# Moving the negated means of two LayerNorms from GpSimd to VectorE, and leaving out GpSimd's drains

**Profiler page.** One profiled execution on the slowest core, in us unless ns is written; L12 is line 12 of the kernel. 1 busy time (PEld: TensorE's weight loads), 2 busy tenths in 40 slices (PEclk: granted clock), 3 DMA queues, 4 the chain that ended last, 5 costly groups with the idle time before them and its releaser, 6 DMA issues.

```text
span 1745.3 us, 23992 instructions; the slowest of 8 cores (1738.7 to 1745.3 us)
## 1 busy us (share of the span) xinstructions
PE 1526.8 (87%) x7888; PEld 630.5 (36%) x7888; DVE 751.0 (43%) x1362; ACT 641.3 (37%) x1081; POOL 140.1 (8%) x188
## 2 busy tenths in 40 slices
PE   1327779999999988999999999993799999999998
PEld 0112223333333333333333333331344444444443
DVE  1415565555555555545554545421004333333333
ACT  0113545565556544555555655551220000000000
POOL 1001101110111011111101111010000000000000
PEclk9557889999999999999999999997899999999999
DMA  8851112111221131222121211148534445334421
GB/s 146 159 94 52 58 37 91 68 73 62 87 83 73 61 109 61 73 79 92 61 74 68 103 61 73 49 133 152 173 130 147 169 174 184 113 132 169 169 73 61
DMA packets 35638, 175.73 MB, mean 101 GB/s; under 512 B 3984, under 2 KB 4000, under 8 KB 33088
## 3 DMA queue, kind: packets, MB, share of 16 engines
q1 hardware_dynamic: 32400, 117.98, 18.7%
q0 software_dynamic: 3120, 56.22, 13.4%
HBM read 129.61 MB, written 67.11 MB: 113 GB/s over the span
## 4 chain that ended last, share of the span: by engine, by line
PE 69%; issue 12%; DVE 9%; ACTq 4%; ACT 3%; DVEq 2%; POOL 0%; DMA 0%; POOLq 0%
PE FB L437 16%; PE YS L497 13%; PE SS L497 13%; PE DQ L353 6%; PE DK L343 4%; PE YS L395 4%; PE SS L376 3%; PE DQ L414 3%; ACTq L507 3%; PE DQ L437 2%; PE YS L400 2%; DVE sb_qn L639 2%; DVE sb_xr L701 1%; ACT sb_E L532 1%; PE DK L414 1%
## 5 line engine op out<-in xcount | busy, mean ns | idle before, releaser
L437 PE MATMUL FB<-sb_ln3T,sb_w 128*128 128x512 bf16 x1856 | 440.7, 380 | 4.9 <-DVE sb_ln3T L707 1.6
L532 ACT ACTIVATE sb_E<-SS 128x1024 bf16<-128x1024 f32 x280 | 285.3, 1019 | 118.2 <-PE SS L376 117.9
L548 ACT ACTIVATE sb_hst<-FB,sb_b1f 128x512 bf16<-128x512 f32 x232 | 159.3, 687 | 292.9 <-PE FB L437 278.8
L437 PEld LDWEIGHTS FB<-sb_ln3T,sb_w 128*128 128x128 bf16 x1856 | 173.8, 98 | 210.5 <-issue 23.1
L506 ACT ACTIVATE sb_st<-sb_st,sb_epsc 128x1 f32<-128x1 f32 x128 | 36.9, 288 | 441.1 <-DVE sb_st L777 425.7
L395 PE MATMUL YS<-sb_E,sb_VR 128*64 128x512 bf16 x560 | 115.8, 409 | 15.2 <-DVE sb_yT L679 15.0
L353 PE MATMUL DQ<-sb_wq,sb_lnT 128*128 128x512 bf16 x512 | 123.0, 385 | 0.0
L669 DVE TENSOR_TENSOR sb_E<-sb_E,sb_masks 128x1024 bf16<-128x1024 bf16 x112 | 77.0, 687 | 105.7 <-ACT sb_E L532 103.6
L629 DVE TENSOR_REDUCE sb_st<-sb_sq 128x8 f32<-128x512 bf16 (+1 forms) x96 | 57.0, 593 | 145.3 <-ACT sb_sq L519 145.1
L376 PE MATMUL SS<-sb_qT,sb_KT 64*128 64x512 bf16 x560 | 111.7, 395 | 7.6 <-ACT sb_E L532 7.6
L497 PE MATMUL SS<-sb_w,sb_hb 128*128 128x512 bf16 x512 | 111.8, 379 | 0.0
(11 more groups left out here) (78 smaller groups left out, 1552.8 us busy)
## 6 DMA issues: line engine op xcount, KB each, us to landing
hs<-sb_hst SPq DMA_DIRECT2D x64, 512.0 KB, 2.9
sb_xa<-x SPq DMA_DIRECT2D x32, 512.0 KB, 4.8
sb_xr<-x SPq DMA_DIRECT2D x32, 512.0 KB, 5.4
sb_w<-w POOLq DMA_DIRECT2D x8, 2048.0 KB, 32.8
x1s<-sb_xr SPq DMA_DIRECT2D x32, 512.0 KB, 2.6
sb_hb<-hs POOLq DMA_DIRECT2D x4, 4096.0 KB, 16.6
sb_w<-hs POOLq DMA_DIRECT2D x4, 4096.0 KB, 16.5
sb_w<-x1s SPq DMA_DIRECT2D x32, 512.0 KB, 4.5
```

The source lines that it names most:

```text
L437: ins = e.matmul(f_bank(f)[:, :], w1[:, off:off + 128], ln3T[sup % 2][:, c * 512:(c + 1) * 512], start=(c == 0), stop=(c == 7))
L532: e.activation(E[n % 3][:, :], SS[:, :], AF.Exp, scale=0.125).then_inc(S["a_exp"], 1)
L548: e.activation(hst[b % 2][:, (f % 4) * 512:(f % 4) * 512 + 512], f_bank(f)[:, :], AF.Relu, bias=b1f[:, m:m + 1]).then_inc(S["a_f"], 1)
```

**Timings so far.**

| what | value |
|---|---|
| time, median of 3 runs | 1747.45 us (1742.93 to 1749.87) |
| the profiled execution's own time | 1747.36 us |
| its span on the slowest core | 1745.3 us (cores 1738.7 to 1745.3) |
| TensorE matmul, busy | 1526.8 us, 87% |
| VectorE, busy | 751.0 us, 43% |
| ScalarE, busy | 641.3 us, 37% |
| GpSimd, busy | 140.1 us, 8% |
| TensorE busy in 200 to 1120 us | 865.68 of 920 us |
| TensorE busy in 1200 to 1310 us | 77.82 of 110 us |

**Computes.**

```python
def _layernorm(x, axis=-1, eps=1e-5):
    m = jnp.mean(x, axis=axis, keepdims=True)
    v = jnp.var(x, axis=axis, keepdims=True)
    return (x - m) / jnp.sqrt(v + eps)
...
    # x: (16, 2048, 1024); attention with 16 heads, 4 key/value heads, window 512, normalised q and k, rotary
    # ffn: relu(x @ w1 + b1) @ w2 + b2 with 4096 hidden columns
    x = x + _layernorm(_L0_attn_ref(_layernorm(x, axis=-1), L0_attn_Wq, L0_attn_Wkv, L0_attn_Wproj), axis=-1)
    x = x + _layernorm(_L0_ffn_ref(_layernorm(x, axis=-1), L0_ffn_w1, L0_ffn_b1, L0_ffn_w2, L0_ffn_b2), axis=-1)
    return x
```

**Modification.** VectorE writes the negated mean itself, right after the aggregation and a drain of its own, and only then signals ScalarE. GpSimd's two small multiplies and its two drains are gone; its normalising operations still wait for ScalarE's signal.

```diff
             def ln1_out(j):
-                _, _, _, mv, rstd, nm = stats(1, j)
+                _, _, _, _, rstd, nm = stats(1, j)
                 e.wait_ge(S["a_ln1"], j + 1)
-                e.tensor_scalar(nm, mv[:, 0:1], -1.0, None, OP.mult)
-                e.drain()
 
                 if j >= 1:
                     e.wait_ge(S["p_t1"], j)
...
             def ln3_out(j):
-                _, _, _, mv, rstd, nm = stats(3, j)
+                _, _, _, _, rstd, nm = stats(3, j)
                 e.wait_ge(S["a_ln3"], j + 1)
-                e.tensor_scalar(nm, mv[:, 0:1], -1.0, None, OP.mult)
-                e.drain()
                 if j >= 1:
                     e.wait_ge(S["p_t3"], j)
...
             def ln_stats(ln, j, src):
-                lo, hi, both, mv, _, _ = stats(ln, j)
+                lo, hi, both, mv, _, nm = stats(ln, j)
                 e.bn_stats(lo, src[:, 0:512])
                 e.bn_stats(hi, src[:, 512:1024])
                 e.drain()
-                e.bn_aggr(mv, both).then_inc(S[f"v_ln{ln}"], 1)
+                e.bn_aggr(mv, both)
+                e.drain()
+                e.tensor_scalar(nm, mv[:, 0:1], -1.0, None, OP.mult).then_inc(S[f"v_ln{ln}"], 1)
```

**After the run.** Run time went down by 3.2%.

The changed kernel takes 0.9682 of the time of the kernel before, 95% interval [0.9636, 0.9729]: 1691 us (executions of 1690.89 and 1691.61) where the kernel before takes 1747 us, some 56 us less. It lies inside the range, 17 us above the figure given. Two more executions of the changed kernel (1816.76 and 1899.49 us), in which the cores of one die ran at a lower granted clock than those of the other, and one of the kernel before (1788.31 us) are left out of these numbers.

A forecast was written before the change was run, and what follows sets the result against it. TensorE sets the time, starved by GpSimd where the change acts. Gains of 46 us at the start and 30 at the end, less 3 for VectorE, make 73 us less: 1674 us, range 1652 to 1700.

The forecast's parts named there:

- What a drain waited for: GpSimd's pauses of 22.45, 45.26 and 41.65 us: a drain lasting until weight loads GpSimd had just issued have landed.
- The start: LayerNorm 1, first three tiles: of TensorE's 73.3 us waiting, all 37.0 at the third and 9 of 36 go, 46 us.
- The end: Before LayerNorm 3's transposes: TensorE's 38.0 us wait goes, but spills slow down while w2 loads; 30 us counted.
- VectorE's new operations: 64 more small operations with a drain each, some 18 us busy on VectorE, 43% busy; 3 us counted as loss.
- The other side: Pauses are data landing, loads compete with x and spills, VectorE's 18 us fall on the path: 1765 us; slower 0.02.

**Why the prediction was right in direction and mechanism, and too low by 17 us.**

**The main cause.** The kernel is faster because GpSimd no longer drains right after issuing weight loads. With both drains put back and the negation left on VectorE it took 1743.82 us against 1748.49 for the kernel before; without them it took 1691. So all but some 4 of the 56 us are the drains', and of the 64 drains only the four with weight loads still under way lasted; the others took about 0.24 us.

**What a drain waited for.** The forecast read it as lasting until the loads had landed. The trace before bears that out to half a microsecond. Timeline of GpSimd in the kernel before, and the landing of two of its loads, sint (the sine table of the rotary step) and wp (the weights of the output projection), in count, KB and us to landing:

```profile
4.89 0.58 POOL L290 DMA_DIRECT2D sb_sint<-sint  x1
...
32.82 0.59 POOL L292 DMA_DIRECT2D sb_wp<-wp  x1
...
53.73 1.35 POOL L268 TENSOR_SCALAR sb_ln<-sb_xa,sb_st 128x1024 bf16<-128x1024 f32 x1 [20.05 <-issue]
...
126.66 1.19 POOL L268 TENSOR_SCALAR sb_ln<-sb_xa,sb_st 128x1024 bf16<-128x1024 f32 x1 [0.24 <-issue]
```

```profile
sb_wp<-wp POOLq DMA_DIRECT2D x1, 2048.0 KB, 20.6
...
sb_sint<-sint POOLq DMA_DIRECT2D x1, 256.0 KB, 26.3
```

The load of sint was issued at 4.89 us and took 26.3 us to land, so until 31.2, and the operation behind the drain started at 31.68; wp was issued at 32.82 and took 20.6, so until 53.4, and the next started at 53.73. The other two drains fit as well: the last of the four w1 loads landed at 112.4 us (56.65 + 55.7) and the operation started at 112.77, the last of the three w2 loads at 1229.3 (1186.29 + 43.0) and the operation at 1229.68. With nothing of GpSimd's under way the drain took 0.24 us, as at 126.66. The profile shows such a pause only as idle time released by nothing. The Trainium skill (Perfetto Trace Analysis, section "DMA Instruction — SWDGE (GPSIMD)") says that the profiled end of a load issued by GpSimd is the end of descriptor generation and not of the data's movement. The trace agrees: the issue of Wq was 0.57 us long and its data landed after 24.8. Whether the drain watches the landing itself or some part of GpSimd's own handling that ends with it, no run here tells.

**The start: 46 us forecast, 45.3 measured.** TensorE had waited 73.3 us for GpSimd ahead of the first three tiles. The third tile's wait of 37.0 us went whole, since GpSimd normalised that tile at 58.94 instead of 112.77 us. Of the first two tiles' 36.3 us the forecast had kept 27 for weights still on their way, and the trace shows 25: 15.4 for Wkv and 9.9 for Wq, which landed after 26.5 us instead of 24.8 although w1, wp and x were under way with it. Of the 48.0 us so freed 45.3 had arrived at the first add into x1 as the mean of the cores, 44.6 on the slowest cores; there TensorE's other idle time up to that point is 2.7 us longer and its busy time 0.7, which was not taken apart further.

**The end: 30 us forecast, 10.1 measured.** This is the step that failed: the price of the spills, the 512 KB stores of first-layer results to HBM, was put too low. The forecast expected TensorE's wait of 38.0 us for GpSimd, ahead of the last tile of LayerNorm 3, to go, and charged 8 us of it because the last first-layer matmuls would then run while w2, the weights of the second layer, is loaded, and their spills slow down; its evidence was one wait of ScalarE of 14.1 us in the kernel before. All but the first microsecond of that wait stood inside TensorE's 38.0 us, so it did not show what the overlap would cost. With the drain of the last tile put back alone TensorE waited 40.6 us in one piece, and the kernel was only 10 us slower than without it. Without it the rest had become waits of ScalarE for spills, which on the slowest core add up to 34.0 us in place of 14.1, and TensorE waits for ScalarE through most of it (before, then after):

```profile
1231.13 1.01 PE L423 MATMUL FB<-sb_ident,sb_ln 128*128 128x128 bf16 x8 [37.96 <-POOL sb_ln L282]
1233.19 3.57 PE L437 MATMUL DQ<-sb_ln3T,sb_w 128*128 128x512 bf16 x8 [1.05 <-DVE sb_ln3T L707]
```

```profile
1161.00 1.01 PE L419 MATMUL FB<-sb_ident,sb_ln 128*128 128x128 bf16 x8 [19.09 <-ACT sb_hst L544]
1163.06 3.57 PE L433 MATMUL DQ<-sb_ln3T,sb_w 128*128 128x512 bf16 x8 [1.05 <-DVE sb_ln3T L705]
...
1175.48 1.89 PE L433 MATMUL FB<-sb_ln3T,sb_w 128*128 128x512 bf16 x8 [1.71 <-ACT sb_hst L544]
...
1191.92 3.57 PE L433 MATMUL FB<-sb_ln3T,sb_w 128*128 128x512 bf16 x8 [9.38 <-ACT sb_hst L544]
1195.29 3.08 PE L433 MATMUL DQ<-sb_ln3T,sb_w 128*128 128x512 bf16 x8
```

Three waits, 30.2 us, stand where one of 38.0 stood. Behind the first and the last of them eight matmuls take 3.57 us instead of 1.89: the granted clock was 0.50 in both groups, the lower of TensorE's two levels (1.2 of 2.4 GHz), after waits of 19.09 and 9.38 us. Behind the wait of 1.71 us they take 1.89. In the kernel before this was paid once, behind the wait of 38.0 us. So on the slowest cores 7.8 us of waiting went, the two slow groups behind the last wait took back 2.9 of them (3.57 and 3.08 us in place of 1.89 each), and with smaller terms 4.5 us are left. On the other seven cores of the changed kernel TensorE's waits for ScalarE there add up to 24.8 to 27.2 us (38.0 to 40.7 for GpSimd before), which is why the mean gain, 10.1 us, is larger. Core 7 of the changed kernel in three windows (stretch in us, its length, busy us of PE, PEld, DVE, ACT and POOL with the number of instructions, granted clock, DMA share, GB/s):

```profile
1132.90:1178.00 45.10, 23.25 (x102) 10.20 (x101) 2.34 (x5) 8.49 (x14) 4.35 (x6) 0.77 0.97 171
1178.00:1196.00 18.00, 8.62 (x32) 3.32 (x30) 0.00 (x0) 2.51 (x5) 0.00 (x0) 0.76 0.91 300
1196.00:1239.60 43.60, 43.60 (x199) 19.56 (x198) 0.00 (x0) 16.76 (x25) 0.00 (x0) 0.98 0.18 73
```

The DMA engines are 97% and 91% busy while w2 and the first reload come in, and TensorE is busy about half of that time; once they are free, it runs through. The cause is shown: with three of the four w2 loads left out a spill landed in 2.7 us instead of 19.8 (medians), the waits for spills fell to 3.9 us, and the kernel took 1663.42 us, 28 us less, in the one execution there is. The first reload of spilled values has a part in it: holding it back by some 70 us left the waits beside w2 as they were, but cost a wait of 11.3 us at its new place. The Trainium skill (DMA: Bandwidth & Descriptors, section "Queues, rings and completion order") says that each DMA engine goes round-robin, a packet at a time, between the queues that have work. The landing times agree in kind: the spill issued at 1134.50 us landed at 1160.08, with two of the three w2 loads still on their way, so it is not stuck until w2 has passed, but it takes seven times as long beside it. TensorE starts a group of eight matmuls every 1.73 us, four groups fill one of the two spill buffers, and they are used in turn, so a buffer is wanted again 6.9 us after it was handed over full: a landing of 2.7 us fits into that, 19.8 us do not. What the forecast lacked was this comparison: it took one wait as the price of the overlap, when each of the four spills issued while the three w2 loads were landing took 16.6 to 33.2 us.

**VectorE's new operations: 3 us of loss forecast, a gain of 2 to 4 measured.** The forecast counted some 18 us more of busy time on VectorE; 64 times 0.21 us is 13.4 of them, and the rest, for the drains, came from no row. They were too many: the 64 negations took 154 ns each, 9.8 us, and VectorE's busy time grew by only 6.3 us (751.0 to 757.3), while another of its small operations became shorter by 5.2 us in all (see the last section). With the drains kept and the negation moved the kernel was 4 us faster [2 to 6], and its last add into x1, GpSimd's work on the last attention tile, came 2.6 us earlier as the mean of the cores. That gain arises around tiles 2 and 3 and tiles 15 to 19, near the beginning of each of the two sequences; elsewhere it changes by 1 us at most. Which chain is shortened there was not isolated.

**The other side.** The forecast's strongest case for a slower kernel, 1765 us, supposed that loads, x and spills would compete for as long as the drains had held. At the end that is largely what happened, 30 us of waiting out of 38; at the start it did not: the matmuls there waited only for Wkv and Wq, issued ahead of the other big loads, and Wq landed just 1.7 us later for the company. That the order of issue is the reason was not tested.

**What to carry to other kernels.**

A drain on GpSimd behind loads that it has issued itself can be a wait for those loads: look for idle time with no releaser that follows such an issue, and compare its end with issue plus landing. Before a stall's length is booked as gain, ask what shares the DMA engines during it: here a stall of 40 us was worth 10, because the work let loose needed stores that land seven times as slowly beside the loads. Ask too whether a wait seen before already lay inside the stall, since then it says little about what it will cost afterwards. A stall that breaks up into several shorter ones can also bring the matmuls back to the lower clock more than once, here twice.

**What was not expected of the hardware.**

Drains behind loads that GpSimd had issued lasted 22.45, 20.05, 45.26 and 41.65 us, and each ended within half a microsecond of the landing of the last load; a drain with none of GpSimd's loads under way costs about 0.24 us. GpSimd's other operations do not share this: with four w1 loads under way its small multiply of tile 2 started at 67.29 us in the kernel before, as soon as ScalarE released it, and the drain behind it then held until 112.77.

A small operation of VectorE was held up by GpSimd's normalising operation. In the kernel before:

```profile
126.66 1.19 POOL L268 TENSOR_SCALAR sb_ln<-sb_xa,sb_st 128x1024 bf16<-128x1024 f32 x1 [0.24 <-issue]
```

```profile
127.09 0.79 DVE L634 TENSOR_SCALAR sb_st<-sb_st 128x20 f32<-128x20 f32 x1 [0.70 <-ACT sb_st L525]
```

VectorE's operation has 20 columns and takes 0.18 us when it runs without GpSimd's beside it; here it took 0.79 and ended some 0.03 us behind GpSimd's, which ended at 127.85. On the slowest core of the kernel before 28 of the 32 such operations overlapped GpSimd's by more than 0.1 us, and each ended that way; the mean was 388 ns. On that of the changed kernel, where GpSimd normalises without a multiply and a drain in front, 6 did, and the mean was 226 ns. What these 5 us of VectorE's time are worth to the kernel was not measured.
